# A selective scan in halves, and two of sixteen gate products on another engine

## The edit

The product with B's row and the scan become two instructions each, one for each half of 512 elements (one channel group); a new semaphore `half_done` tells that the first half of a scan, and with it bank 1, is done. In iterations 4 and 10 ACT's relu and POOL's gate product are left out, and one DVE instruction after the scan makes both, straight from the scores in PSUM. Five pieces change their place in the AT tables.

```diff
+    BY_DVE = (4, 10)
 # AT_ACT
-    "conv0": 17
+    "conv0": 16
 # AT_DVE
-    "xc0": 21
+    "xc0": 19
 # AT_POOL
-    AT_POOL = {"norm": 1, "chosen": 28, "rest": 34, "sum": 43}
+    AT_POOL = {"norm": 1, "chosen": 30, "rest": 34, "sum": 42}
...
 # POOL
             def gate(stage, now, i, n, ago=0, reused=True):
                 wait_emptied(pool, stage, now, f"S{i}", ago)
-                if i % 2 == 0:
+                if i - 1 in BY_DVE:
+                    wait_emptied(pool, stage, now, f"S{i - 1}", ago)
+                if i % 2 == 0 or i - 1 in BY_DVE:
...
-                                        ALU.mult).then_inc(hg_ready, 1)
+                                        ALU.mult).then_inc(hg_ready, 2 if i - 1 in BY_DVE else 1)
...
-                    if i >= GATE_LAG:
+                    if i >= GATE_LAG and i - GATE_LAG in BY_DVE:
+                        pass
+                    elif i >= GATE_LAG:
                         gate(stage, s, i - GATE_LAG, n - GATE_LAG, reused=stage != "first" or i >= GATE_LAG + 4)
...
 # ACT
-                    k = wait_filled(act, stage, s, f"S{i}")
-                    if stage != "first" or i >= 4:
-                        act.wait_ge(hg_ready, n - 4)
-                    nc.scalar.activation(relu_s[:, i % 4], ps[:, RING + k], ACT.Relu).then_inc(emptied[k], 1)
+                    if i not in BY_DVE:
+                        k = wait_filled(act, stage, s, f"S{i}")
+                        if stage != "first" or i >= 4:
+                            act.wait_ge(hg_ready, n - 4 - ((i - 4) % N in BY_DVE))
+                        nc.scalar.activation(relu_s[:, i % 4], ps[:, RING + k], ACT.Relu).then_inc(emptied[k], 1)
...
 # DVE
+            def gate_relu(stage, s, i):
+                k = wait_filled(dve, stage, s, f"S{i}")
+                dve.wait_ge(g_in[i // 2 % 2], 32 * (s.b * (N // 4) + i // 4 + 1))
+                if stage != "first" or i >= 4:
+                    dve.wait_ge(moe_done, s.b * N + i - 3)
+                nc.vector.scalar_tensor_tensor(hg[:, i % 4], ps[:, RING + k], 0.0, Gs[:, i // 2 % 2, i % 2], ALU.max,
+                                               ALU.mult).then_inc(emptied[k], 1)
...
+                    b_row = ps[:, 2 - i % 2 * 2]
                     if stage != "first" or i >= 1:
-                        dve.wait_ge(scan_done, n - 1)
-                    low = 1 - i % 2
-                    b_row = ps[:, 2 * low].unsqueeze(1).broadcast_to([P, H, L])
-                    if low:
-                        nc.vector.tensor_tensor(ps[:, 1:3], dtu[:, s.par], b_row, ALU.mult).then_inc(dbu_ready, 1)
-                    else:
-                        nc.vector.tensor_tensor(ps[:, 1::-1], dtu[:, s.par, ::-1], b_row, ALU.mult).then_inc(dbu_ready, 1)
+                        dve.wait_ge(half_done, n - 1)
+                    nc.vector.tensor_tensor(ps[:, 1], dtu[:, s.par, 0], b_row, ALU.mult).then_inc(dbu_ready, 1)
+                    nc.vector.tensor_tensor(b_row, dtu[:, s.par, 1], b_row, ALU.mult).then_inc(dbu_ready, 1)
                     pieces(stage, s, 3 * i + 1)
...
-                    dve.wait_ge(dbu_ready, n)
-                    nc.vector.tensor_tensor_scan(h[:, i % 2].rearrange("p h t -> p (h t)"),
-                                                 dA[:, i % 2].rearrange("p h t -> p (h t)"),
-                                                 ps[:, low:low + 2].rearrange("p h t -> p (h t)"), 0.0, ALU.mult,
+                    dve.wait_ge(dbu_ready, 2 * n - 1)
+                    nc.vector.tensor_tensor_scan(h[:, i % 2, 0], dA[:, i % 2, 0], ps[:, 1], 0.0, ALU.mult,
+                                                 ALU.add).then_inc(half_done, 1)
+                    dve.wait_ge(dbu_ready, 2 * n)
+                    nc.vector.tensor_tensor_scan(h[:, i % 2, 1], dA[:, i % 2, 1], b_row, 0.0, ALU.mult,
                                                  ALU.add).then_inc(scan_done, 1)
+                    if i in BY_DVE:
+                        gate_relu(stage, s, i)
...
 # PE, sum_moe
-                pe.wait_ge(hg_ready, s.b * N + i + 1)
+                if i in BY_DVE:
+                    wait_emptied(pe, stage, s, f"S{i}")
+                else:
+                    pe.wait_ge(hg_ready, s.b * N + i + 1)
```

More of the change, by code:

```diff
@@ L54, in mamba_moe @@
     PAIRS = E * F // P
+    BY_DVE = (4, 10)
+    assert all(i % 2 == 0 and i < N - 2 for i in BY_DVE)
     assert PAIRS == N and PART == BC and R + N < PART and T * P == L and L == 512
@@ L63, in mamba_moe @@
           "dt": 28, "z0": 41, "z1": 43, "gT": 32}
-    AT_ACT = {"yT": 5, "m": 13, "glu": 36, "xT": 12, "logits": 20, "conv0": 17, "conv1": 19, "xdbl": 23,
+    AT_ACT = {"yT": 5, "m": 13, "glu": 36, "xT": 12, "logits": 20, "conv0": 16, "conv1": 19, "xdbl": 23,
           "dt": 28, "z0": 41, "z1": 45, "gT": 33, "xn": 4, "moe": 5, "exp": 31, "round": 31, "ln": 39,
           "residual": 47}
-    AT_DVE = {"yz": 4, "glu": 38, "fin": 41, "stats": 3, "xT": 13, "gates": 24, "xc0": 21, "xc1": 23, "bc": 26,
+    AT_DVE = {"yz": 4, "glu": 38, "fin": 41, "stats": 3, "xT": 13, "gates": 24, "xc0": 19, "xc1": 23, "bc": 26,
           "z0": 42, "z1": 44, "dt": 47}
-    AT_POOL = {"norm": 1, "chosen": 28, "rest": 34, "sum": 43}
+    AT_POOL = {"norm": 1, "chosen": 30, "rest": 34, "sum": 42}
     JOBS = {"yT": ["yT0", "yT1"], "m": ["m"], "glu": ["g1", "g0"], "fin": ["fin0", "fin1"], "xT": ["xnT", "xn2T"],
@@ L209, in mamba_moe @@
         hg_ready = sem("hg_ready")
+        half_done = sem("half_done")
         scan_done, hc_ready, y_done, moe_done = sem("scan_done"), sem("hc_ready"), sem("y_done"), sem("moe_done")
```

## What the kernel has to compute

```python
# Mamba: per state n, a recurrence over the 512 rows, for 256 channels
dA  = jnp.exp(dt[..., None] * A)
dBu = (dt * u)[..., None] * Bm[:, :, None, :]
h   = dA_t * h + dBu_t                      # for each row t
y   = jnp.einsum('lbdn,bln->bld', hs, Cm) + u * D
# experts: the gate is zero but for the top 4
scores = jax.nn.relu(jnp.einsum('nd,edf->nef', xt, keys))
scores = scores * gate_full[:, :, None]
out = jnp.einsum('nef,efv->nv', scores, values)
```

## The kernel as it stood

| | us |
|---|---|
| Time, median of 3 runs (lowest to highest) | 1243.11 (1242.81 to 1245.26) |
| The profiled execution: its time | 1243.04 |
| The profiled execution: its span in the trace | 1241.3 |
| PE busy | 1059.2 (85% of the span) |
| DVE busy | 1078.1 (87%) |
| ACT busy | 903.2 (73%) |
| POOL busy | 1096.2 (88%) |
| Chain that ended last, share by engine | DVE 38%, PE 35%, issue 16%, ACT 4%, POOL 3% |

### Profiler output for the unedited kernel

How to read it: one execution, slowest core, us unless ns; L and a number is a source line. 1 busy time by engine, 2 the same in 40 slices (tenths; PEclk the granted TensorE clock), 3 DMA queues, 4 the chain that set the end, 5 groups by cost and what they waited for, 6 DMA issues and landing times.

```text
span 1241.3 us, 18156 instructions
## 1 busy us (share of the span) xinstructions
PE 1059.2 (85%) x5299; PEld 742.9 (60%) x5299; DVE 1078.1 (87%) x1086; ACT 903.2 (73%) x1472; POOL 1096.2 (88%) x680
## 2 busy tenths in 40 slices
PE   5497997979889898997979889797997979889886
PEld 3365665647556665665647566565765657566554
DVE  4588988989899898989989899898889989899895
ACT  4657787777877777786777877777787777877663
POOL 1489989899998989989898998989989898998995
PEclk9699999999999999999999999999999999999999
DMA  4234344353533444443353533444443353534441
GB/s 96 80 116 133 118 123 120 103 148 110 155 102 102 122 136 120 135 121 104 101 154 101 155 102 111 127 121 123 134 121 103 102 155 104 153 104 121 126 136 51
DMA packets 78326, 147.43 MB, mean 119 GB/s; under 512 B 9466, under 2 KB 27842, under 8 KB 78274
## 3 DMA queue, kind: packets, MB, share of 16 engines
q1 hardware_dynamic: 78274, 146.92, 40.7%
HBM read 141.12 MB, written 5.77 MB: 118 GB/s over the span
## 4 chain that ended last, share of the span: by engine, by line
DVE 38%; PE 35%; issue 16%; ACT 4%; POOL 3%; DVEq 2%; DMA 1%; POOLq 0%; SPq 0%; ACTq 0%
DVE h L864 18%; PE ps L892 8%; PE ps L919 7%; DVE ps L855 7%; PE ps L879 7%; DVE ps L858 7%; PE ps L1009 6%; PE ps L995 3%; PE ps L966 2%; PE ps L1018 2%; DVE dtu L736 2%; POOL hg L389 2%; POOL hC L437 1%; DVEq L675 1%; DVE gates_left L706 1%
## 5 line engine op out<-in xcount | busy, mean ns | idle before, releaser
L437 POOL TENSOR_TENSOR hC<-h,Cs 128x1024 f32<-128x1024 f32 x256 | 608.6, 2377 | 47.1 <-DVE h L864 42.8
L864 DVE TENSOR_TENSOR_SCAN h<-dA,ps 128x1024 f32<-128x1024 f32 x256 | 585.3, 2286 | 30.1 <-POOL hC L437 0.8
L600 ACT ACTIVATE dA<-dt,a_neg 128x511 f32<-128x511 f32 x512 | 341.2, 717 | 99.9 <-POOL dt L379 62.6
L389 POOL TENSOR_TENSOR hg<-relu_s,Gs 128x512 f32<-128x512 f32 x256 | 343.1, 1340 | 27.5 <-ACT relu_s L658 27.5
L879 PE MATMUL ps<-ident,hC 128*128 128x128 f32 x2062 | 272.5, 275 | 11.4 <-DVE hC L771 6.8
L879 PEld LDWEIGHTS ps<-ident,hC 128*128 128x128 f32 x2062 | 243.0, 142 | 62.0 <-issue 34.0
L1009 PE MATMUL ps<-hg,val_sb 128*128 128x512 f32 x512 | 263.0, 596 | 6.1 <-POOL hg L389 6.1
L892 PE MATMUL ps<-xnT,key_t 128*128 128x512 f32 x768 | 245.4, 428 | 14.4 <-DVE outb L757 14.4
L1018 PE MATMUL ps<-bc,pick_b 96*128 96x512 f32 x256 | 167.8, 655 | 92.9 <-DVE h L864 92.7
L658 ACT ACTIVATE relu_s<-ps 128x512 f32<-128x512 f32 x256 | 151.6, 592 | 70.6 <-PE ps L892 67.7
L855 DVE TENSOR_TENSOR ps<-dtu,ps 128x1024 f32<-128x1024 f32 x128 | 157.2, 1228 | 9.9 <-DVE h L864 0.5
(11 more groups left out here) (111 smaller groups left out, 1159.8 us busy)
## 6 DMA issues: line engine op xcount, KB each, us to landing
Cs<-c_rows SPq DMA_DIRECT2D x128, 512.0 KB, 3.9
Gs<-g_rows SPq DMA_DIRECT2D x256, 256.0 KB, 4.3
xt<-in_L_attn_x_dram SPq DMA_DIRECT2D x16, 256.0 KB, 3.0
out_dram<-outb SPq DMA_DIRECT2D x16, 256.0 KB, 2.8
g_rows<-gT SPq DMA_DIRECT2D x16, 64.0 KB, 1.6
c_rows<-rows SPq DMA_DIRECT2D x16, 32.0 KB, 1.6
hC<-in_L_attn_in_proj_w_dram SPq DMA_DIRECT2D x1, 256.0 KB, 3.0
hC<-n_L_attn_out_proj_w_dram SPq DMA_DIRECT2D x1, 128.0 KB
```

The source lines that it names most:

```text
L389: nc.gpsimd.tensor_tensor(hg[:, i % 4], relu_s[:, i % 4], Gs[:, i // 2 % 2, i % 2], ALU.mult).then_inc(hg_ready, 1)
L437: nc.gpsimd.tensor_tensor(hC[:, i % 4], h[:, i % 2], c_row, ALU.mult).then_inc(hc_ready, 1)
L600: last = nc.scalar.activation(dA[:, i % 2, hh, 1:L], dt[:, s.par, hh, 1:L], ACT.Exp, scale=a_neg[:, hh, i:i + 1])
L864: nc.vector.tensor_tensor_scan(h[:, i % 2].rearrange("p h t -> p (h t)"), dA[:, i % 2].rearrange("p h t -> p (h t)"), ps[:, low:low + 2].r ...
```

## Timing with the edit

Run time went down by 1.4%.

| | before | after |
|---|---|---|
| Time, median (lowest to highest), us | 1244.09 (1242.81 to 1245.26, 4 runs) | 1226.42 (1225.16 to 1226.90, 4 runs) |
| Span of the profiled execution, us | 1241.3 | 1223.3 |
| DVE busy, us (share of the span) | 1078.1 (87%) | 1085.8 (89%) |
| POOL busy, us (share) | 1096.2 (88%) | 1055.1 (86%) |
| ACT busy, us (share) | 903.2 (73%) | 887.4 (73%) |

The changed kernel takes 0.9857 of the time before, 95% interval 0.984 to 0.9874: about 17.7 us less. 1222 us was predicted, with a range of 1200 to 1241.

The account below looks back on a forecast made before the run. The chain was taken to run through PE first, then mostly DVE's product and scan; 2.1 us saved less 0.6 gives about 1.5 a sequence, 1.3 counted, times 16 about 21 us: 1222 us, range 1200 to 1241.

Parts of the forecast that it names:

- Only the last stretch of a sequence pays: Of each 75.5 us sequence, only the remaining 48 us or so, some ten iterations mostly on DVE, can pay for faster DVE.
- 3.41 us for an undisturbed iteration instead of 3.75: DVE, product to product: two half products about 1.16 us, two half scans about 2.25, so 0.34 us less.
- 0.12 for an iteration with a piece in it: Six of ten late iterations have a piece already covering one of the two gaps, and save about 0.12 us.
- Four undisturbed iterations in that stretch: About four of the ten iterations in DVE's late stretch are undisturbed, each taking 0.34 us less.
- waits for ScalarE on z stay: DVE's chain keeps its waits for ACT on z, so 1.3 of about 1.5 us a sequence is counted.
- Iteration 10's gate product costs 0.6 us net: On DVE in the late stretch, it takes back about 0.6 us of the 2.1 us saved a sequence.
- the halves as worth 2.1 us a sequence: Half products and half scans save 2.1 us over the ten late iterations, before iteration 10's gate product is taken off.
- GpSimd needs the relief to keep up: POOL loses two products of 1.34 us a sequence, needed to keep up with faster DVE; off the chain, no further gain.
- The strongest way to a slower kernel: First xc piece stalls DVE on ACT's tanh; with iteration 4's gate product loses some 2 us: about 1254 us; slower 0.15.

## Afterwards

### Why the prediction was right, and which term of it was wrong

The kernel became 17.7 us faster (1244.09 to 1226.42) because product and scan no longer wait for each other's end on VectorE, and because the gate product and relu moved out of iteration 10 take away the waits that the faster VectorE would have met. With the halves alone the kernel gained 10.7 us; with the gate products alone it lost 15.1; with both it gained about 18, at the old places (1225.6 us) as at the new. The halves are the cause, and the moved products are worth something only with them. That the time came so near to the forecast is in part luck, as the terms below show.

- **Only the last stretch of a sequence pays: right for the whole change.** The forecast was that, from the products of `u * D` at a sequence's beginning to its second convolution (about 27 us), the chain lies on TensorE without a gap, and a faster VectorE gains nothing there. (The chain before holds one relu of ScalarE in it, 0.61 us.) Measured from DVE's `yz` product to its first MAX8, that stretch took 29.73 us before and 29.74 after. DVE's time went into longer waits: 1.53 us before an `xc` piece, where the longest had been 0.86. But the equal times hide two small terms: with the halves alone the stretch took 29.50 us, 0.23 less, and with the pair of iteration 4 moved as well (old places) 29.75.
- **3.41 us for an undisturbed iteration instead of 3.75: right**, measured 3.43. The estimate came from the starts of independent instructions behind a scan and behind a short instruction from PSUM, and not from their durations; by durations (2 x 0.68 + 2 x 1.20 = 3.76) the halves would have looked useless. The Trainium skill's page "Perfetto Trace Analysis" (Optimizing Scalar/DVE Operations) says that the latency which a profile shows holds about twice the fixed cost of data access that keeps the engine busy, since the half that acknowledges the writes overlaps with the next instruction. The trace agrees that a row's end overlaps: a half scan of 1.21 us hands over after 1.13, a half product of 0.68 after 0.58.
- **0.12 for an iteration with a piece in it: right**, 4.14 to 4.00 us where the GLU's piece stands behind the scan, and 0.69 for all such iterations of the stretch, without the `dtu` product's own change, where 6 x 0.12 = 0.72 was counted.
- **Four undisturbed iterations in that stretch: wrong, this is the mis-sized term.** Three were undisturbed before (from the starts of the products at 610.26, 614.01, 617.76 and 621.52 us), and they saved 0.17, 0.33 and 0.33 us (the second without its gate product), 0.83 in place of 1.36. The rest saved 0.91 where 0.72 was counted, 0.22 of it by luck, because the `dtu` product (of `dt` and `xc`, once a sequence) happened to meet GpSimd at a better moment (1.46 to 1.24 us). Less the 0.58 of the gate product that is 1.16 us a sequence, measured as 44.11 to 42.95; the sum had said 1.5, cut to 1.3 because waits for ScalarE on z stay. They did stay whole, 2.91 us before and 2.92 after. Times 16 the 1.16 is 18.6, near the 17.7 us measured.
- **Iteration 10's gate product costs 0.6 us net: its price was right (0.58), the sign of the whole was not.** The sum took the halves as worth 2.1 us a sequence without it. They are worth 0.33 there then (44.11 to 43.78; 0.57 over the whole period, 73.85 to 73.28): ScalarE, with all its relus, delivered `dA` 0.80 us late to the scan of iteration 12, and the `dtu` product took 1.67 us instead of 1.25. Both end with the moved pair: with iteration 10's alone no scan waited for `dA`, and `dtu` took 1.40. So taken one by one, the halves gave 0.33 us and not 2.1, and the pair of iteration 10 on top of them gave 0.66 more (43.78 to 43.12, old places) and did not take 0.6: two wrong terms with a sum not far off, which is luck.
- **GpSimd needs the relief to keep up: not as it was meant.** In none of the 14 periods compared, of any kernel, did a scan wait for `hC`, GpSimd's product with C's row; only in the first sequence one to three scans did, for 1.02 us at most. GpSimd's load counts through the `dtu` product, which can't work while a GpSimd product runs; and it was ScalarE, to which the prediction gave no such wait, that came next in line. Between the halves alone and both together (old places, 7.7 us) the rows give 0.31 us a sequence to the wait for `dA`, after the price of the gate product, and 0.33 to the stretch behind `dtu`; the first stretch takes 0.25 back. That is where the time went, and not yet which engine's relief moved it: relu and product always moved together. Moving only ScalarE's copy of `gT` behind `dA` cut the wait from 0.80 to 0.30 us but made the GLU late, and the kernel took 1259.9 us.
- **The strongest way to a slower kernel (the first `xc` piece ahead of a scan stalls DVE, with the gate product of iteration 4, beyond TensorE's stretch): the stall came, the loss did not.** DVE waited 1.53 us there, and the stretch still ended at 29.74 us, since TensorE sets its end. With the four changed places put back the kernel took 1225.6 us, the same as with them.

### What to carry to other kernels

Where two dependent instructions of one engine alternate, read their period from start to start and compare it with the hand-over to an independent instruction: the difference is what halves can take, and the busy time on the page (which rose here, from 1078.1 to 1085.8 us) does not show it. Before counting the gain over a stretch, count the undisturbed iterations in its rows one by one, and look at the slack of every other engine that feeds the loop there: the first to be late was an engine busy for only 73% of the span. A piece of work that costs the bottleneck 0.58 us can still be a gain, if it lies where the bottleneck would wait (0.80 us here) and moving it lets the late engine come sooner. And look at the single periods before trusting a median: one of 30.31 us here stood for periods of 29.5 and 31.1.

### What the runs showed of the hardware

- A VectorE product with both inputs in SBUF and GpSimd's products exclude each other. In all eight kernels `dtu` (1,024 elements), but for the first one, before which GpSimd had nothing running, ended 1.07 to 1.10 us after the GpSimd instruction that ran when it started (1.15 in one case), so its duration in the timeline runs from 1.20 to 3.37 us with the phase; a gate product of 512 elements that came meanwhile took 2.27 us instead of 1.27. The Trainium skill's page "SBUF — State Buffer" (SBUF: two separate sides) states this: the port pair that the two engines share is locked for a whole instruction, by a VectorE operation with two SBUF inputs too when the GpSimd one reads SBUF, and the other is blocked. The trace agrees, with those numbers. The scans and half products, with one input in PSUM, took 1.19 to 1.22 and 0.67 to 0.70 us in every kernel with halves, whatever GpSimd did beside them (busy for 86% of the span after).
- A scan goes at half the pace of a product: hand-over after 2.20 us for 1,024 elements and 1.13 for 512, so 2.09 ns per element, where the products go from 1.12 (647.49 to 648.61 us before, with `yz` behind a product) to 0.58 us, 1.05 ns per element. The cost of cutting one in two is what remains, 0.04 us per product and 0.06 per scan.
- TensorE's granted clock fell in some periods to 0.50, the lower of its two levels (1.2 and 2.4 GHz). Where that met the first stretch, which lies on TensorE, the stretch took 1.62 us more: 29.73 to 31.35 us before. Right ahead of it TensorE had been busy for 2.37 of 4.0 us (573.1 to 577.1); in the next sequence it was so too (648.6 to 652.6), and the clock stayed. Such stretches are 2 of 14 periods before, 3 after, 0 with both at the old places, 1 with the halves alone, 4 with halves and new places, 7 with iteration 10's pair alone and 1 with `gT` later; why they differ was not shown. The scatter between runs of one kernel goes with the clock in part: with `gT` later 1253.0 us at a mean granted clock of 0.973 and 1268.0 at 0.962, with iteration 10's pair alone 1224.0 at 0.976 and 1231.3 at 0.964.
